# Counting edges with contiguous one-hots, in a graph layer with a routed feed-forward

## The diff under test

- The one-hots are laid out with the chunk outside: for each of a duo's four chunks, 120 row marks (or 126 column marks) lie one behind the other; before, the four chunks' marks of one place lay side by side. The keys are stored twice, and the comparison runs over pairs.
- x, the adjacency tiles, gamma and beta are loaded in transfers of 128 rows, where 125 are used; a result tile is stored as 112 and 13 rows.
- The first tile's products run pass by pass (high by high, low by high, high by low), each with its own waits; the second tile's transposes and the turning of the edges stand in between. The window's conversion stands behind the first message tile. The low halves of the bias are made earlier, and ScalarE issues the bias transfers. Sampled destinations come as an input of their own.
- GpSimd adds beta to a tile as soon as that tile is normalised, ahead of the next reciprocal deviation, and VectorE takes the next tile's statistics before its one-hots and not behind them.
- The low halves of w1, w2 and the router are made behind the last one-hots, and the router waits for them.

```diff
...
 PARTS = 10
 PART = N_NODES // PARTS
 HOT_ROWS = GROUP * PARTS
+HOT_COLS = PART + 1
 PER_TILE = -(-ROWS // GROUP)
+LOADED = 128
...
-WARM = [4, 7, 4]
+WARM = [4, 3, 2]
 BIAS_ROWS = 24
+FLAG_COLS = 64
...
-        key_col = sb("key_col", [128, 2, GROUPS, WCHUNKS], f16)
+        key_col = sb("key_col", [128, 2, GROUPS, WCHUNKS, 2], f16)
         hot_row_flat = sb("hot_row", [128, HOT_SLOTS * 2 * WCHUNKS * HOT_ROWS], f16)
-        hot_col_flat = sb("hot_col", [128, HOT_SLOTS * 2 * WCHUNKS * PART], f16)
-
-        hot_row = hot_row_flat[:, :].rearrange("p (q r c) -> p q r c", q=HOT_SLOTS, c=2 * WCHUNKS)
-        hot_col = hot_col_flat[:, :].rearrange("p (q r c) -> p q r c", q=HOT_SLOTS, c=2 * WCHUNKS)
+        hot_col_flat = sb("hot_col", [128, HOT_SLOTS * 2 * WCHUNKS * HOT_COLS], f16)
+
+        hot_row = hot_row_flat[:, :].rearrange("p (q c r) -> p q c r", q=HOT_SLOTS, c=2 * WCHUNKS)
+        hot_col = hot_col_flat[:, :].rearrange("p (q c r) -> p q c r", q=HOT_SLOTS, c=2 * WCHUNKS)
...
-            sp.dma_start(dst_all[:, :], dst.rearrange("(p k) -> p k", p=ROWS)).then_inc(dst_in, 16)
+            sp.dma_start(samples_raw[:, :], dst_samples[:, :]).then_inc(samples_in, 16)
 
             def load_x(t):
-                sp.dma_start(x_all[:, t, :], x[t * ROWS:(t + 1) * ROWS, :]).then_inc(x_in[t], 16)
+                sp.dma_start(x_all_rows[:, t, :], x[t * ROWS:t * ROWS + LOADED, :]).then_inc(x_in[t], 16)
...
-            sp.wait_ge(bias_done, 1)
-            sp.wait_ge(bias_cleared, 1)
-            for n in range(2):
-                sp.dma_start(bias[n:n + 1, :, :].rearrange("a k n -> a (k n)").rearrange("a (p n) -> a p n", p=BIAS_ROWS),
-                             bias_halves[:, n, :]).then_inc(bias_moved, 16)
             sp.wait_ge(win_in, 16)
-            for row, to in ((beta, bet), (gamma, gam)):
-                sp.dma_start(to[:, :], row.partition_broadcast(ROWS)).then_inc(affine_in, 16)
+            for row, to in ((beta, bet_rows), (gamma, gam_rows)):
+                sp.dma_start(to[:, :], row.partition_broadcast(LOADED)).then_inc(affine_in, 16)
...
             sp.dma_start(src_all[:, :], src.rearrange("(p k) -> p k", p=ROWS)).then_inc(src_in, 16)
+            sp.dma_start(dst_all[:, :], dst.rearrange("(p k) -> p k", p=ROWS)).then_inc(dst_in, 16)
...
-                    sp.dma_start(adj[:, tile, :], rows_dram[GROUP * PER_TILE * tile:GROUP * PER_TILE * tile + ROWS, :])\
+                    sp.dma_start(adj_loaded[:, tile, :], rows_dram[GROUP * PER_TILE * tile:GROUP * PER_TILE * tile + LOADED, :])\
                         .then_inc(counts_in[tile], 16)
...
                 sp.wait_ge(out_done, i + 1)
-                sp.dma_start(out[i * ROWS:(i + 1) * ROWS, :], s_all[:, i, :]).then_inc(stored, 16)
-            sp.wait_ge(stored, 16 * TILES)
+                sp.dma_start(out[i * ROWS:i * ROWS + STORED, :], s_all[0:STORED, i, :]).then_inc(stored, 16)
+                sp.dma_start(out[i * ROWS + STORED:(i + 1) * ROWS, :], s_all[STORED:ROWS, i, :]).then_inc(stored, 16)
+            sp.wait_ge(stored, 16 * 2 * TILES)
...
-            pool.iota(base_row[:, :, :], [[PARTS * ROWS, TILES + 1], [PARTS * GROUP, PER_TILE], [0, WCHUNKS]], base=-1,
+            pool.iota(base_row[:, :, :], [[PARTS * ROWS, TILES + 1], [PARTS * GROUP, PER_TILE], [0, WCHUNKS]], base=0,
                       channel_multiplier=0,
                       allow_small_or_imprecise_dtypes=True).then_inc(const_done, 1)
-            pool.iota(iota4[:, :, :], [[1, PART + 1], [0, 2 * WCHUNKS]], base=0, channel_multiplier=0,
+            pool.iota(places[:, :], [[1, HOT_COLS]], base=0, channel_multiplier=0,
                       allow_small_or_imprecise_dtypes=True).then_inc(const_done, 1)
...
             pool.wait_ge(affine_in, 32)
-            for t in range(TILES):
-                if t + 3 < TILES:
-                    inv_std(var_done, rstd_done, mv, ve, rstd, t + 3)
+
+            def add_beta(t):
                 pool.wait_ge(h_done, t + 1)
                 pool.tensor_tensor(x_all[:, t, :], x_all[:, t, :], bet[:, :], ALU.add).then_inc(xb_done, 1)
+
+            add_beta(0)
+            for t in range(1, TILES):
+                add_beta(t)
+                if 2 <= t < TILES - 1:
+                    inv_std(var_done, rstd_done, mv, ve, rstd, t + 1)
...
-            for k in range(2):
+            act.wait_ge(bias_done, 1)
+            act.wait_ge(bias_cleared, 1)
+            for n in range(2):
+                act.dma_start(bias[n:n + 1, :, :].rearrange("a k n -> a (k n)").rearrange("a (p n) -> a p n", p=BIAS_ROWS),
+                              bias_halves[:, n, :]).then_inc(bias_moved, 16)
+            for k in range(KC):
                 act.wait_ge(wn_in[k], 16)
                 split_hi(wn_raw[:, k, :], wn_hi[:, k, :])
 
@@ -399,14 +416,9 @@
                 act.activation(hT_hi[:, t % 2, :, :], p_T[:, 0:KC * ROWS], ACT.Copy, scale=SH).then_inc(hT_hi_done, 1)
 
             turned_high_h(0)
-            for raw, hi, arrived, ks in ((wn_raw, wn_hi, wn_in, range(2, KC)), (ws_raw, ws_hi, ws_in, range(KC))):
-                for k in ks:
-                    act.wait_ge(arrived[k], 16)
-                    split_hi(raw[:, k, :], hi[:, k, :])
-
-
-            act.wait_ge(win_in, 16)
-            act.activation(win[:, :, :], win_i.rearrange("p (a b) -> p a b", a=2), ACT.Copy).then_inc(win_f_done, 1)
+            for k in range(KC):
+                act.wait_ge(ws_in[k], 16)
+                split_hi(ws_raw[:, k, :], ws_hi[:, k, :])
...
                 act.wait_ge(g_made, t + 1)
                 act.activation(g_hi[:, t, :], p_G[0:ROWS, :], ACT.Copy, scale=SG / (SH * SW)).then_inc(g_hi_done, 1)
+                if t == 0:
+                    act.wait_ge(win_in, 16)
+                    act.activation(win[:, :, :], win_i.rearrange("p (a b) -> p a b", a=2), ACT.Copy).then_inc(win_f_done, 1)
...
-            def h_times(t, w_hi, w_lo, n, bank_, made, first_lo=None):
-                to = bank_[0:ROWS, :]
+            def first_h_times(w_hi, first, to):
+                pe.wait_ge(hT_hi_done, 1)
                 for k in range(KC):
-                    if first_lo is not None:
-                        pe.wait_ge(w_lo_done, first_lo + k + 1)
+                    pe.wait_ge(w_hi_done, first + k + 1)
+                    pe.matmul(to, hT_hi[:, 0, k, :], w_hi[:, k, :], start=(k == 0), stop=False)
+                pe.wait_ge(hT_lo_done, 1)
+                for k in range(KC):
+                    pe.matmul(to, hT_lo[:, 0, k, :], w_hi[:, k, :], start=False, stop=False)
+
+            def first_h_times_low(w_lo, first, to, n, made):
+                for k in range(KC):
+                    pe.wait_ge(w_lo_done, first + k + 1)
+                    pe.matmul(to, hT_hi[:, 0, k, :], w_lo[:, k, :], start=False, stop=False)
+                pe.wait_ge(bias_scales_done, 2)
+                pe.wait_ge(bias_moved, 32)
+                pe.matmul(to, sh_rows[:, :], bias[:, n, :], start=False, stop=True).then_inc(made, 1)
+
+            def h_times(t, w_hi, w_lo, n, to, made):
+                pe.wait_ge(hT_hi_done, t + 1)
+                for k in range(KC):
                     pe.matmul(to, hT_hi[:, t % 2, k, :], w_hi[:, k, :], start=(k == 0), stop=False)
                     pe.matmul(to, hT_hi[:, t % 2, k, :], w_lo[:, k, :], start=False, stop=False)
+                pe.wait_ge(hT_lo_done, t + 1)
+                for k in range(KC):
                     pe.matmul(to, hT_lo[:, t % 2, k, :], w_hi[:, k, :], start=False, stop=False)
-                if first_lo == 0:
-                    pe.wait_ge(bias_scales_done, 2)
-                    pe.wait_ge(bias_moved, 32)
                 pe.matmul(to, sh_rows[:, :], bias[:, n, :], start=False, stop=True).then_inc(made, 1)
+
+            def turn_edges():
+                pe.wait_ge(win_f_done, 1)
+                for n in range(2 * WCHUNKS):
+                    kind, c = divmod(n, WCHUNKS)
+                    ins = pe.transpose(p_R[:, GROUPS * n:GROUPS * (n + 1)], win[:, kind, 128 * c:128 * (c + 1)],
+                                       ident[0:GROUPS, 0:GROUPS])
+                ins.then_inc(edges_turned, 1)
...
                     for c in range(WCHUNKS):
                         at = WCHUNKS * (g % 2) + c
                         ins = pe.matmul(p_A[m % 2][0:HOT_ROWS, PART * (g % 4):PART * (g % 4 + 1)],
-                                        hot_row[:, duo % HOT_SLOTS, :, at], hot_col[:, duo % HOT_SLOTS, :, at],
+                                        hot_row[:, duo % HOT_SLOTS, at, :], hot_col[:, duo % HOT_SLOTS, at, 0:PART],
                                         start=(c == 0), stop=(c == WCHUNKS - 1))
                 ins.then_inc(counts_made, 1)
...
             pe.wait_ge(const_done, 4)
             keep_warm(WARM[0])
             for k in range(SAMPLES):
+                if k == SAMPLES // 2:
+                    keep_warm(WARM[1])
                 pe.wait_ge(below_done, 1 + k // (SAMPLES // 2))
```

(129 more changed lines are left out.)

## What the kernel has to compute

```python
h = layernorm(x)
msg = h[dst] @ W_neigh.T + b_neigh
neigh = segment_sum(msg, src, 1250) / maximum(deg, 1)
g = h + relu(h @ W_self.T + b_self + neigh)
x = x + layernorm(g) * gamma + beta
t = layernorm(x)
probs, idx = top_k(softmax(t @ router_w.T), 2)    # 64 experts, 512 places each
y = gelu(t @ w1.T + b1) @ w2.T + b2
x = x + y * (sum of the probs that found a place)
```

## Baseline

| what | value |
|---|---|
| time, median of 3 (lowest to highest) | 213.65 us (213.1 to 213.96) |
| the profiled execution: its time, its span | 212.03 us, 210.2 us |
| busy in the span: PE, PEld, DVE, ACT, POOL | 188.2, 137.9, 158.9, 84.9, 48.9 us |
| mean granted TensorE clock | 0.956 |
| busy from 40 to 100 us: PE, DVE | 59.8, 56.6 us |
| SyncE's queue waits for ScalarE's staged counts, in all | 18.1 us |
| SyncE's queue waits for count writes to land, in all | 38.0 us |

### One profiled run, no edit

How to read it: one execution, slowest core, us unless ns; L and a number is a source line. 1 busy time by engine, 2 the same in 40 slices (tenths; PEclk the granted TensorE clock), 3 DMA queues, 4 the chain that set the end, 5 groups by cost and what they waited for, 6 DMA issues and landing times.

```text
span 210.2 us, 3398 instructions
## 1 busy us (share of the span) xinstructions
PE 188.2 (90%) x1190; PEld 137.9 (66%) x1190; DVE 158.9 (76%) x426; ACT 84.9 (40%) x168; POOL 48.9 (23%) x91
## 2 busy tenths in 40 slices
PE   5975999999999999999946999999999999979930
PEld 2734677777888778777625666586776776757710
DVE  3575999999899989998400567589489599888870
ACT  2264146255444434343200134257257348476700
POOL 5460434044040409300000121210211211350000
PEclk9996999999999999999995599999999999999995
DMA  4945554533534344335320000000010020103122
GB/s 132 306 148 158 152 183 139 143 65 88 124 80 92 74 122 102 63 78 124 77 49 32 0 3 2 0 0 3 0 39 9 12 60 30 52 2 94 28 85 88
DMA packets 20886, 15.97 MB, mean 76 GB/s; under 512 B 14771, under 2 KB 15533, under 8 KB 20868
## 3 DMA queue, kind: packets, MB, share of 16 engines
q1 hardware_dynamic: 20736, 15.50, 27.3%
q0 software_dynamic: 96, 0.23, 0.4%
q10 hardware_dynamic: 36, 0.01, 0.0%
HBM read 9.87 MB, written 5.86 MB: 75 GB/s over the span
## 4 chain that ended last, share of the span: by engine, by line
PE 54%; DMA 19%; DVE 12%; ACT 4%; issue 4%; POOL 3%; SPq 1%; DVEq 1%; ACTq 0%; POOLq 0%
DMA counts<-count_stage 11%; PE p_A L563 9%; PE p_A L525 4%; PE p_S L667 4%; PE p_S L668 3%; DMA bias<-bias_halves 3%; PE p_S L546 3%; PE p_S L547 3%; PE p_G L546 3%; PE p_S L548 3%; PE p_G L547 3%; PE p_G L548 3%; DMA x_all<-in_x 3%; PE p_G L667 2%; PE p_G L668 2%
## 5 line engine op out<-in xcount | busy, mean ns | idle before, releaser
L563 PEld LDWEIGHTS p_A<-hot_col,hot_row 128*120 128x120 f16 x220 | 27.4, 190 | 1.7
L877 DVE TENSOR_TENSOR hot_row<-iota,key_col 128x480 f16<-128x480 f16 x55 | 26.5, 481 | 2.2 <-PE p_A L563 2.2
L563 PE MATMUL p_A<-hot_col,hot_row 128*120 128x125 f16 x220 | 28.0, 293 | 0.0
L877 DVE TENSOR_TENSOR hot_col<-iota,key_col 128x500 f16<-128x500 f16 x55 | 26.7, 485 | 0.0
L364 POOL TENSOR_SCALAR ve<-squares 125x1 f32<-125x1 f32 x20 | 5.8, 288 | 81.6 <-ACT wn_hi L455 62.6
L667 PE MATMUL p_G<-g_hi,adj 125*125 125x512 f16 x50 | 19.3, 386 | 4.8 <-DMA adj<-counts 4.8
L416 ACT ACTIVATE count_stage<-p_A 120x500 f16<-120x500 f32 (+1 forms) x28 | 16.2, 579 | 11.8 <-PE p_A L563 7.6
L667 PE MATMUL p_S<-g_hi,adj 125*125 125x512 f16 x50 | 20.2, 404 | 0.0
L668 PE MATMUL p_S<-g_lo,adj 125*125 125x512 f16 x50 | 20.0, 399 | 0.0
L455 ACT ACTIVATE wn_hi<-wn_raw,neg_mean 125x512 f32<-125x512 f32 x10 | 7.2, 720 | 30.8 <-DVE neg_mean L788 30.8
L668 PE MATMUL p_G<-g_lo,adj 125*125 125x512 f16 x50 | 19.2, 384 | 0.0
(11 more groups left out here) (160 smaller groups left out, 427.7 us busy)
## 6 DMA issues: line engine op xcount, KB each, us to landing
counts<-count_stage SPq DMA_DIRECT2D x27, 117.2 KB, 5.9
adj<-counts SPq DMA_DIRECT2D x10, 305.2 KB
x_all<-in_x SPq DMA_DIRECT2D x10, 250.0 KB
result<-s_all SPq DMA_DIRECT2D x10, 250.0 KB
wn_raw<-in_w_neigh_t SPq DMA_DIRECT2D x4, 256.0 KB, 6.0
ws_raw<-in_w_self_t SPq DMA_DIRECT2D x4, 256.0 KB, 9.0
w_raw<-in_w_t SPq DMA_DIRECT2D x2, 512.0 KB, 10.9
bet<-in_beta SPq DMA_DIRECT2D x1, 250.0 KB
```

The costliest lines, as they stand in the source:

```text
L563: ins = pe.matmul(p_A[m % 2][0:HOT_ROWS, PART * (g % 4):PART * (g % 4 + 1)], hot_row[:, duo % HOT_SLOTS, :, at], hot_col[:, duo % HOT_SLOT ...
L877: ins = dve.tensor_tensor(hot[:, q, :, :], iota4[:, first:first + n, :], keys[:, kind:kind + 1, :].broadcast_to([128, n, 2 * WCHUNKS]), AL ...
```

## A guess before measuring

TensorE was taken to set the pace from about 29 to 101 us, with VectorE nearly as full. Sum: 213.65 - 12 - 2.5 + 2 - 0.5, about 200.5 us, range 195 to 206.

## On the chip

Run time went down by 7.8%.

| | before | after |
|---|---|---|
| time, median of 10 runs (lowest to highest) | 212.96 us (211.92 to 214.18) | 198.37 us (195.13 to 200.38) |
| ratio, 95% interval | 1 | 0.922 (0.9165 to 0.9275) |
| the profiled execution: its time, its span | 212.03, 210.2 us | 198.53, 196.4 us |
| mean granted TensorE clock | 0.956 | 0.945 |
| queue waits for staged counts, for landed writes | 18.1, 38.0 us | 25.6, 33.3 us |

On both the kernel is faster, by 14 to 17 us; the forecast was 13.

A forecast was written before the change was run, and what follows sets the result against it.

The forecast's parts named there:

- The step that failed: After the loop: rows in sixteenths may shorten the last count write, last adjacency load and final store a little; 0.5 us.
- The counting matmul at 57 instead of 116 ns: Counting loop on TensorE: contiguous operands bring a matmul to some 60 ns, so 220 matmuls give back about 12 us.
- The queue would take back 2 us: Write queue: a faster loop leaves it less slack (18 us of waiting for ScalarE before), so 2 us are given back.
- An earlier bias transfer frees 2.5 us at the start: First message tile: bias issued near 5.5 us by ScalarE, not 10, frees perhaps 2.5 us; the window gather may then limit.
- VectorE keeps its one-hot rate, and beta goes beside fp32 work: Loop: one-hots stay at 0.32 us; moving beta saves about 1.1 us in each of seven or eight tiles.
- The rival way to be slower: Four-dimensional one-hots take 0.53 us instead of 0.32, VectorE becomes the bound, about 220 us; chance of slower 0.06.

## Afterwards

### Why the prediction was right in its time and wrong in its cause

**The main cause is the transfers of 128 rows.** Put alone on the kernel before, they took the time to 0.937 of it, 197.58 us; with them alone undone in the changed kernel, nothing of the gain was left (209.78 us, ratio 1.002). A transfer of 125 rows used 0.32 of the DMA engines' time, 5 of 16; one of 112 rows used all.

Where that gain lies can be read from two profiled executions, before and with the transfers alone, whose spans are 210.2 and 195.8 us (the kernel before took 212.96 us on the first one's chip, 211.18 us on the second's):

- The first adjacency read is issued 8.2 us earlier. Of this, 3.8 us lie ahead of the first counting matmul (25.58 us, not 29.34), 1.0 us is the queue, which was still issuing loads when the first counts were staged, and 3.4 us pass between the first count write and the first read (9.3 us, not 12.7; a write landed in 3.4 us, not 5.9, in the median).
- The last read takes 1.8 us less, and the wait for the final store 3.3 us less (1.8, not 5.1).
- The rest behind the last read is another 2.7 us shorter; TensorE no longer idles there and keeps its clock. The loop itself is 1.6 us longer.

In the changed kernel, 125 rows for x, gamma and beta alone cost 6 to 7 us, for the adjacency reads alone 3 to 5 us.

Step by step:

- *The step that failed: the prediction priced the transfers at 0.5 us ("may shorten both a little, and the final store").* It knew the row counts, but applied them to the last write, read and store alone, without a measured price, and left out the loads ahead of the loop. The trace of before had the signs: a busy share of about a third in the otherwise quiet last store, and loads issued up to the first count write.
- *The counting matmul at 57 instead of 116 ns was worth 12 us, it said, since TensorE sets the pace.* The duration was right to 3 ns (57 measured, 60 forecast), and so was the pace before: TensorE worked 59.8 of 60 us from 40 to 100 us. The worth was not, because the next limits stand close behind. With the layout alone VectorE's one-hots took over, and the gain was 1.9 us (ratio 0.991). In the changed kernel the count writes took over; putting the old layout back there cost 4 to 5.5 us. With the counts written in runs of 1,000 bytes as well (the counts then lie in the wrong places, so only the time counts), the kernel took 187.68 us, 11.2 us less than the changed kernel with the old layout: close to the 12, but only with the writes out of the way. The old layout with such writes was not run.
- *The queue would take back 2 us.* The mechanism was right and the size too small. From 52 us on the chain goes from write to write, and the runs of 1,000 bytes, the same bytes in a quarter of the packets, took 6 to 8 us off the changed kernel.
- *The clock was not in the sum.* In the changed kernel TensorE idles before the neighbour sums and then runs 10 us at half the clock, 4.4 us longer from the last read to the end than with the transfers alone. The kernel before lost time there too, at 0.50 from 110 to 120 us; against it the stretch from the last read to the end, without the wait for the last store, is 1.7 us longer (94.7, not 93.0).
- *An earlier bias transfer frees 2.5 us at the start.* The wait was real, but the gain did not follow from moving it. With the 128-row transfers alone the bias transfer, still issued by the old queue at 8.25 us, was no longer waited for: its matmul ran at 14.48 us, where it had been at 17.90. With all transfers at 125 rows in the changed kernel it ran at 15.18, 2.7 us earlier, and yet the first count write was issued at 33.52 us, later than before (32.08).
- *VectorE keeps its one-hot rate, and beta goes beside fp32 work.* The rate held (0.33 us from one one-hot to the next). The stretched one-hots fell from nine to five, three of them at the first tiles, and all one-hots together from 53.2 to 48.6 us: 4.6 us, where about 8 were forecast. The rival way to be slower, one-hots at the rate of the fp32 norm, did not happen.
- *The new start, beta's place and the late halves* were not run alone. Together they brought nothing of their own: with all transfers at 125 rows the kernel with the new layout took 0.991 of the time of before without these three parts and 1.002 with them (same chip); with 128 rows and the old layout it was 0.937 without and 0.948 with them (two chips). That is about 1% more each time. Which of the three costs it is open.

The forecast of 200.5 us was near by luck, because errors offset each other: 6 to 10 us too much for the matmul and 2.5 us for a start that brought nothing, against 13 us too little for the transfers.

### What to carry to other kernels

Look at the busy share of the DMA engines in a window in which one transfer runs alone: here a share of a third went with 125 rows, and three padded rows were worth 6%. Before a faster engine is priced, ask what limits next: here VectorE's one-hots, and behind them the writes of the results, took over the pace, and the engine's new idle time cost clock in the next stage. Where one queue issues early loads and later stores, slow loads can delay the first store and all that waits for its buffer (counts staged from 25.74 us on were written from 33.52 on with all transfers at 125 rows).

### What the runs showed of the hardware

- A store of 125 rows used 0.32 of the 16 DMA engines' time and moved 111 GB/s; one of 112 rows used all of it and moved 287 GB/s.
- With a step of 8 bytes between the elements of both operands, a matmul of 120 by 125 took 116 ns; contiguous, 57 ns. Both operands changed together, so which of them costs it isn't shown.
- A bias transfer of 3 KB took 6.88 us while loads of 125 rows were under way, and TensorE waited 3.2 us for it; with loads of 128 rows it was not waited for.
- Count writes of 117 KB landed in 4.7 us in runs of 250 bytes and in 2.5 us in runs of 1,000 (medians, new layout). In the two kernels with the old layout and 128 rows, runs of 250 bytes landed in 3.3 and 3.4 us.
- TensorE worked 0.50 us from 95 to 100 us in the changed kernel, and its granted clock was 0.50 from 100 to 110 us; where it worked 4.86 us from 100 to 105 us, the clock was 1.00 then and up to 110.
